# Convolution stage: two GpSimd segment additions and one VectorE segment sum change their places in the round

## The chip, the cores and the metric

The kernel runs on 8 cores of one Trainium2 chip. The metric is the device time of the slowest core in microseconds. Each core runs its engines in parallel, each engine its own list of instructions in order: TensorE (PE in the profile; PEld is its weight load), VectorE (DVE), ScalarE (ACT), GpSimd (POOL) and SyncE (SP, which issues the DMAs here). They order each other by semaphores: an instruction behind an unmet wait holds up everything behind it on its engine.

## What is computed

32 images of 128 channels and 48 x 48 pixels pass two blocks, each with a group norm (32 groups) before it and a residual around it:

```python
x = x + _L0_conv_ref(_gn(x), ...)   # convolution with weights made from the image
x = x + _L1_conv_ref(_gn(x), ...)   # attention over 64 landmarks, with a pseudo-inverse

# in the second block, per image: landmarks are means over segments of 36 pixels
q_land = q.reshape(b, h, m, l, d).mean(axis=3)
k_land = k.reshape(b, h, m, l, d).mean(axis=3)
attn2 = softmax(q_land @ k_land^T)            # 64 x 64 for each of 8 heads
z = attn2^T / (max(col sums) * max(row sums)) # the maxima over all images and heads
```

The start of the pseudo-inverse divides by maxima over all 32 images, so every core computes the first block and the landmark softmax of all 32 images, and the rest for 4 images of its own.

## The kernel before

Three phases stand one behind the other, each a block of five instruction lists: `phase_conv` (to about 366 us), `phase_pinv` and `phase_attention`. The change is in `phase_conv`.

There every engine runs a function `one(t)` for t = -3 to 34, a round. A round works on several images at once, each at another step: image t+3 is loaded and its sums are taken, t+2 gets its statistics and its weights, t+1 is convolved, t gets its residuals, and t-1, t-2 and t-3 go on towards the landmark softmax. The order of each engine's work within a round is written out by hand.

The names that the change and the prediction touch, with their lines:

- POOL. `rstd(t)` (L245) raises the variances to the power -1/2, for image t+2 and for landmarks t-2 together. It waits for `statistics(t)`. `wait(n_xs, t + 3)` then waits for VectorE's scaled weights of image t+2. `image_half(t+3)` (L227) adds the two halves of an image, 128 x 1152. `x1_half_1(b)` (L234) adds the two halves of each of the 64 segments of block output b, 36 pixels to 18; it waits for all four residuals of image b and drains. `x1_half_2(b)` (L240) adds 18 to 9, with a drain ahead. `normalise(t-3)` (L260) scales the softmax, `spread_keys(t-3)` (L254) spreads the keys over heads and waits for ScalarE's `landmarks_out` (L472, tile c_qk). In rounds 0 to 7 a memset (L291) clears a tile that a later phase needs.
- VectorE. `residual(t, k)` (L303) adds bias and input to the convolution's output, four times an image, and counts `resid`. `statistics(t)` (L309 to L314) makes the variances. `maxima(n, k)` (L322) takes the window maxima of an image, in three parts; k = 0 stands ahead of `scale`. `scale(t)` (L330 to L340) waits for `rstd` and writes, among others, the scaled weights c_wcs (L335, counted in `n_xs`) and the scaled landmarks c_xl (L340). `landmark_sums(b)` (L356) adds 9 to 1 per segment, waits for `x1_half_2(b)` and counts `x1_sums`, for which ScalarE's mean waits a round later. `last_sums` (L361) does the whole sum for the last image. `tap_factors` (L346 to L351) follows.
- SP loads image b once the residuals of image b-5 are written.

POOL's order in round t before: `spread_keys(t-3)`, `x1_half_1(t-1)`, `rstd(t)`, wait for `n_xs`, `x1_half_2(t-1)`, `image_half(t+3)`, `normalise(t-3)`, memset.
VectorE's order before: residuals 0 and 1, `statistics(t)`, `maxima(t+3, 0)`, `scale(t)`, score maximum, residuals 2 and 3, `landmark_sums(t-1)`, `tap_factors(t+2)`, softmax factor, `maxima(t+3, 1)` and `(t+3, 2)`.

Of the kernel before, what the change touches and what calls it, by code (L numbers as in the profile page):

```python
# [13 lines left out]
B, C, HH, WW = 32, 128, 48, 48  # L14
# [108 lines left out]
def phase_conv(nc, g):  # L123
# [8 lines left out]
    with ExitStack() as ph:  # L132
# [47 lines left out]
        here = lambda b: 0 <= b < B  # L180
# [10 lines left out]
        def rounds(one):  # L191

            for t in range(-3, B + 3):
                one(t)
# [3 lines left out]
        @block.sync  # L198
        def _(sp):
            def load(b):  # L200
                if b >= XRING:
                    sp.wait_ge(resid, OGR * (b - XRING + 1))
                sp.dma_start(X[:, b % XRING, :], x[b]).then_inc(x_loaded[b % XRING], 16)

            load(0)
            sp.dma_start(K[:], g["consts"]).then_inc(k_loaded, 16)
            sp.dma_start(T[:], g["tables"]).then_inc(t_loaded, 16)
            load(1)
            sp.dma_start(g["W"][:], g["weights"]).then_inc(w_loaded, 16)
            for b in range(2, B):  # L210
                load(b)

        @block.gpsimd
        def _(pool):
            p = nc.gpsimd

            def wait(semaphore, value):

                pool.wait_ge(semaphore, value)
                pool.sem_inc(pool_gate, 1)  # L220

            def image_half(u):

                wait(x_loaded[u % XRING], 16 * (u // XRING + 1))
                if u >= 1:
                    wait(x_mean, u)
                p.tensor_tensor(hx[:], X[:, u % XRING, 0:N // 2], X[:, u % XRING, N // 2:N], ALU.add).then_inc(x_half, 1)  # L227

            def x1_half_1(b):

                wait(resid, OGR * (b + 1))
                p.drain()
                seg = X1[:, b % MINE, :].rearrange("p (m s) -> p m s", s=SEG)
                p.tensor_tensor(sum1[:], seg[:, :, 0:SEG // 2], seg[:, :, SEG // 2:SEG], ALU.add)  # L234

            def x1_half_2(b):
                if b >= 1:
                    wait(x1_sums, b)
                p.drain()
                p.tensor_tensor(sum2[:], sum1[:, :, 0:SEG // 4], sum1[:, :, SEG // 4:SEG // 2], ALU.add).then_inc(x1_half, 1)  # L240

            def rstd(t):

                wait(st_var, turn(t))
                p.tensor_tensor(r2[:], v2[:], mhalf[:], ALU.pow).then_inc(st_rstd, 1)  # L245

            def spread_keys(l):

                wait(l_qk, l + 1)
                if l >= FIRST:  # L250
                    p.tensor_scalar(QL[:, l - FIRST, :], qk[:, 0, :], QSCALE / SEG, 1.0, ALU.mult, ALU.mult)
                    p.tensor_scalar(KL[:, l - FIRST, :], qk[:, 1, :], 1.0 / SEG, 1.0, ALU.mult, ALU.mult)
                    p.drain()
                p.tensor_tensor(kbd[:], qk[:, 1:2, :].to_broadcast([128, NH, LM]),  # L254
                                pmask[:].unsqueeze(2).to_broadcast([128, NH, LM]), ALU.mult).then_inc(l_kbd, 1)

            def normalise(y):

                wait(l_rc, y + 1)
                p.tensor_tensor(XALL[:, y % (2 * MINE), :].rearrange("p (a j) -> p a j", a=PAIRS), ex[:],  # L260
                                RC[:, y, :].unsqueeze(2).to_broadcast([128, PAIRS, LM]), ALU.mult).then_inc(l_xs, 1)

            blocks = (*g["XD"], *g["BD"])
            p.memset(neg[:], -1e30)
            p.memset(mhalf[:], -0.5)
            p.memset(st[:], 0.0)
            p.memset(XS[:], 0.0)
            p.memset(FP[:], 0.0)
            wait(k_loaded, 16)
            p.tensor_scalar(pmask[:], K[:, K_HP:K_HP + NH], 1.0 / (SEG * SEG), 1.0, ALU.mult, ALU.mult)  # L270
            p.drain()
            pool.sem_inc(zeroed, 1)

            def one(t):

                if here(t - 3):
                    spread_keys(t - 3)
                if here(t - 1) and t - 1 < B - 1:
                    x1_half_1(t - 1)
                if here(t + 2) or here(t - 2):  # L280
                    rstd(t)
                if here(t + 2):
                    wait(n_xs, t + 3)
                if here(t - 1) and t - 1 < B - 1:
                    x1_half_2(t - 1)
                if here(t + 3):
                    image_half(t + 3)
                if here(t - 3):
                    normalise(t - 3)
                if 0 <= t < len(blocks):  # L290
                    p.memset(blocks[t][:], 0.0)  # L291

            rounds(one)

        @block.vector
        def _(dve):
            v = nc.vector

            def residual(b, k):

                half, par = k // 2, k % 2
                dve.wait_ge(out_ready, 2 * b + half + 1)
                v.scalar_tensor_tensor(out_rows(X1[:, b % MINE, :], half, par), PS[:, O_BANK + par:O_BANK + par + 3:2, 0:YCOLS].rearrange("p h (i w) -> p h i w", w=WW),  # L303
                                       bias_o[:], out_rows(X[:, b % XRING, :], half, par), ALU.add, ALU.add).then_inc(resid, 1)

            def statistics(t):

                dve.wait_ge(st_ps, turn(t))
                v.tensor_copy(gm2[:], pS[:, 0:2])  # L309
                v.tensor_scalar(gseg[:], pS[:, 1:2], float(SEG), None, ALU.mult)  # L310
                v.drain()
                v.scalar_tensor_tensor(g2[:], pS[:, 0:2], 1.0, gm2[:], ALU.mult, ALU.mult)
                v.drain()
                v.scalar_tensor_tensor(v2[:], pS[:, 2:4], EPS, g2[:], ALU.add, ALU.subtract).then_inc(st_var, 1)  # L314

            def maxima(n, k):

                if k == 0:
                    dve.wait_ge(x_loaded[n % XRING], 16 * (n // XRING + 1))
                side = HH // KK  # L320
                part = X[:, n % XRING, side * WW * k:side * WW * (k + 1)].rearrange("p (r l c) -> p l r c", r=side, l=KK)
                v.tensor_reduce(raw2[:, n % 2, KK * k:KK * (k + 1)], part, axis=AX.XY, op=ALU.max)  # L322
# [30 lines left out]
            def landmark_sums(b):  # L353

                dve.wait_ge(x1_half, b + 1)
                v.tensor_reduce(lsum[:, b % 2, :], sum2[:], axis=AX.X, op=ALU.add).then_inc(x1_sums, 1)  # L356

            def last_sums(b):

                v.drain()  # L360
                v.tensor_reduce(lsum[:, b % 2, :], X1[:, b % MINE, :].rearrange("p (m s) -> p m s", s=SEG), axis=AX.X, op=ALU.add).then_inc(x1_sums, 1)  # L361

            def score_max(l):

                dve.wait_ge(l_sim, l + 1)
                v.tensor_reduce(nmx[:], pL[:, 256:512].rearrange("p (a j) -> p a j", a=PAIRS), axis=AX.X, op=ALU.max, negate=True).then_inc(l_max, 1)  # L366
# [6 lines left out]
            def column_max(j):  # L373

                dve.wait_ge(col_ready, j + 1)
                v.tensor_reduce(RM[:, j:j + 1], pL[:, 256:512], axis=AX.X, op=ALU.max).then_inc(col_max, 1)
# [6 lines left out]
            def one(t):  # L383

                chain = here(t + 2) or here(t - 2)
                if here(t):
                    residual(t, 0)
                    if sums_due(t):
                        column_max(t // 4 - 1)
                    residual(t, 1)  # L390
                if chain:
                    statistics(t)
                if here(t + 3):
                    maxima(t + 3, 0)
                if chain:
                    scale(t)
                if here(t - 3):
                    score_max(t - 3)
                if here(t):
                    residual(t, 2)  # L400
                    residual(t, 3)
                if here(t - 1) and t - 1 < B - 1:
                    landmark_sums(t - 1)
                if t == B - 1:
                    last_sums(t)
                if here(t + 2):
                    tap_factors(t + 2)
                if here(t - 3):
                    softmax_factor(t - 3)
                if here(t + 3):  # L410
                    maxima(t + 3, 1)
                    maxima(t + 3, 2)
                if t == B + 2:
                    column_max(B // 4 - 1)
# [1214 lines left out]
```

## Time and profile before

| what | value |
|---|---|
| median of 3 runs | 841.41 us (840.11 to 842.25) |
| profiled execution | 840.3 us, span of its slowest core 838.5 us |
| spans of the 8 cores | 835.6 to 838.5 us |
| PE busy over the span | 728.4 us, 87% |
| VectorE busy | 620.7 us, 74% |
| ScalarE busy | 587.4 us, 70% |
| POOL busy | 381.7 us, 46% |

All rows are of the slowest core of one profiled execution, in microseconds from the start of its span. A busy share is an average over stages; within the convolution the shares are others than over the span. In a timeline row the bracket gives how long the engine was idle just before, and what released it; "x2" merges two instructions. "Granted clock" is the share of full speed at which TensorE was let run.

### The profile page before, as it was taken

How to read it: one execution, taken by the hardware profiler on the slowest of the kernel's cores; microseconds unless marked ns; L12 is line 12 of the kernel's file. 1: busy time of each engine (PE TensorE's matmuls, PEld its weight loads, DVE VectorE, ACT ScalarE, POOL GpSimd, SP SyncE). 2: the span in 40 equal slices, each digit the busy share in tenths (PEclk: the TensorE clock that was granted, in tenths of full speed). 3: DMA queues.
4: the chain of work that ended last, by engine and by line, in shares of the span. 5: the costliest groups of instructions: out<-in, count | busy, mean ns of one | idle time of the engine just before them, and what ended most of it. 6: DMA issues, size and time to landing. Idle time of an engine off the chain costs nothing. (4 is left out here: it accounts for less than half of the span.)

```text
span 838.5 us, 16451 instructions; the slowest of 8 cores (835.6 to 838.5 us)
## 1 busy us (share of the span) xinstructions
PE 728.4 (87%) x6022; PEld 409.4 (49%) x6022; DVE 620.7 (74%) x1211; ACT 587.4 (70%) x1351; POOL 381.7 (46%) x323
## 2 busy tenths in 40 slices
PE   1998889898989898358977899999999999999996
PEld 0444444444444444238875554446544555446542
DVE  3798889888888887539997474775747584676856
ACT  3799999999999997427977567745667367654541
POOL 3488888888888887427722042002400033002300
PEclk9999999999999999559998999999999999999998
DMA  8333444444333320000002000001000100001001
GB/s 266 135 115 114 117 117 125 125 124 129 118 114 114 114 59 1 1 0 2 2 1 57 1 2 1 0 1 59 1 1 1 48 10 1 1 1 57 1 1 57
DMA packets 8191, 45.97 MB, mean 55 GB/s; under 512 B 688, under 2 KB 2992, under 8 KB 3632
## 3 DMA queue, kind: packets, MB, share of 16 engines
q1 hardware_dynamic: 8112, 44.92, 17.2%
q8 instruction: 49, 0.80, 0.4%
q14 instruction: 30, 0.25, 0.1%
HBM read 40.20 MB, written 4.72 MB: 54 GB/s over the span
## 5 line engine op out<-in xcount | busy, mean ns | idle before, releaser
L553 PE MATMUL PS<-c_FP,c_Wd 128*64 128x288 f32 x768 | 106.5, 411 | 0.7 <-ACT c_FP L454 0.7
L303 DVE SCALAR_TENSOR_TENSOR X<-PS,c_bias_o,c_X 128x576 f32<-128x576 f32 x128 | 98.3, 802 | 1.8 <-PE PS L522 1.8
L1128 DVE TENSOR_REDUCE pm<-PS 128x1 f32<-128x384 f32 x96 | 50.3, 553 | 59.9 <-PE PS L1472 59.6
L322 DVE TENSOR_REDUCE c_raw<-c_X 128x3 f32<-128x768 f32 x96 | 86.9, 929 | 0.2 <-issue 0.2
L227 POOL TENSOR_TENSOR c_hx<-c_X 128x1152 f32<-128x1152 f32 x32 | 84.2, 2633 | 3.8 <-DVE c_wcs L335 3.5
L540 PE MATMUL PS<-c_X,c_wcs 128*32 128x384 f32 (+1 forms) x768 | 78.3, 498 | 1.2 <-ACT c_FP L454 0.5
L1232 ACT ACTIVATE E<-PS 128x384 f32<-128x384 f32 x96 | 45.2, 493 | 43.3 <-PE PS L1404 43.2
L1119 DVE TENSOR_REDUCE M<-PS 128x8 f32<-128x512 f32 x72 | 49.4, 687 | 33.4 <-PE PS L1368 33.1
L1224 ACT ACTIVATE E<-PS 128x512 f32<-128x512 f32 x72 | 43.0, 597 | 43.3 <-PE PS L1344 42.8
L234 POOL TENSOR_TENSOR c_sum<-X 128x1152 f32<-128x1152 f32 x31 | 71.0, 2290 | 4.9 <-issue 4.6
L1098 POOL TENSOR_TENSOR E<-E 128x512 f32<-128x512 f32 x32 | 43.1, 1347 | 66.0 <-ACT E L1224 66.0
L428 ACT ACTIVATE c_junk<-c_X 128x2304 bf16<-128x2304 f32 x32 | 68.8, 2150 | 1.8 <-DMA c_X<-in_x 1.0
L1154 DVE RECIPROCAL rec<-PS 128x384 f32<-128x384 f32 x24 | 61.2, 2549 | 10.7 <-PE PS L1436 10.7
L553 PEld LDWEIGHTS PS<-c_FP,c_Wd 128*64 128x64 f32 x768 | 51.5, 135 | 34.6 <-ACT c_FP L454 3.3
L439 ACT ACTIVATE c_junk<-X 128x2304 bf16<-128x2304 f32 x32 | 67.7, 2116 | 0.0
L454 ACT ACTIVATE c_FP<-PS,c_fb 128x384 f32<-128x384 f32 x96 | 53.6, 605 | 17.4 <-PE PS L540 17.3
L522 PE MATMUL PS<-c_Y,c_T 32*128 32x288 f32 x512 | 56.0, 451 | 1.3 <-DVE X L303 1.3
L1054 POOL TENSOR_TENSOR KBDA<-KL,K 64x256 f32<-64x256 f32 x4 | 2.4, 607 | 118.4 <-PE PS L1404 118.2
L240 POOL TENSOR_TENSOR c_sum<-c_sum 128x576 f32<-128x576 f32 x31 | 40.5, 1307 | 33.4 <-DVE c_wcs L335 33.1
L480 ACT ACTIVATE c_ex<-PS,c_nmx 128x64 f32<-128x64 f32 x128 | 38.4, 313 | 22.8 <-DVE c_nmx L366 22.8
L1344 PE MATMUL PS<-QBDA,kTA 128*128 128x256 f32 x144 | 47.5, 412 | 1.3 <-ACT RES L1240 1.3
L1462 PE MATMUL PS<-XN,W 128*128 128x384 f32 x96 | 43.4, 534 | 5.7 <-ACT VP L1260 2.9
(199 smaller groups left out, 1742.5 us busy)
## 6 DMA issues: line engine op xcount, KB each, us to landing
c_X<-in_x SPq DMA_DIRECT2D x32, 1152.0 KB, 6.3
out<-X SPq DMA_DIRECT2D x3, 1152.0 KB, 4.2
out<-X SPq DMA_DIRECT2D x1, 768.0 KB, 3.3
c_T<-in_tables SPq DMA_DIRECT2D x1, 609.5 KB, 10.7
TM<-in_skew SPq DMA_DIRECT2D x1, 512.0 KB, 6.5
TNP<-in_skew SPq DMA_DIRECT2D x1, 512.0 KB, 7.4
out<-X SPq DMA_DIRECT2D x1, 384.0 KB, 2.3
K<-in_consts SPq DMA_DIRECT2D x1, 377.0 KB, 8.9
```

Source lines behind the costliest of these rows:

```text
L227: p.tensor_tensor(hx[:], X[:, u % XRING, 0:N // 2], X[:, u % XRING, N // 2:N], ALU.add).then_inc(x_half, 1)
L234: p.tensor_tensor(sum1[:], seg[:, :, 0:SEG // 2], seg[:, :, SEG // 2:SEG], ALU.add)
L303: v.scalar_tensor_tensor(out_rows(X1[:, b % MINE, :], half, par), PS[:, O_BANK + par:O_BANK + par + 3:2, 0:YCOLS].rearrange("p h (i w) -> ...
L322: v.tensor_reduce(raw2[:, n % 2, KK * k:KK * (k + 1)], part, axis=AX.XY, op=ALU.max)
L428: a.activation(junk[:, u % 2], src, ACT.Square, scale=N ** -0.5, accum_out=st[:, u % 2, 2:3])
L439: a.activation(junk1[:, b % 2], src, ACT.Square, scale=N ** -0.5, accum_out=st[:, b % 2, 3:4]).then_inc(x1_squared, 1)
L454: a.activation(FP[:, per * c:per * (c + 1), 1:WW + 1], PS[:, f_bank(c), F_COLS[c]].rearrange("p (i w) -> p i w", w=WW), ACT.Relu, bias=fb[ ...
L522: last = mm(PS[:, O_BANK + q, 0:YCOLS], wfz[rows, q, :], Y[rows, b % 2, YCOLS * half:YCOLS * (half + 1)], start=True, stop=True)
L540: last = mm(dst[:, WW * (first - per * c):WW * (last_ - per * c)], wcs[:, m % 2, :], rows[:, r0:r0 + 2 * (last_ - first) - 1:2, :], start= ...
L553: last = mm(PS[64 * h:64 * (h + 1), Y_BANK + half, Y_COLS], Wd[:, m % 2, 64 * dx:64 * (dx + 1)], FP[:, i0:i0 + 2 * per - 1:2, dx:dx + WW], ...
L1128: v.tensor_reduce(pm3[:, p, c:c + 1], PS[:, AUX[bank], 0:CW], axis=AX.X, op=ALU.max).then_inc(aux_free[bank], 1)
L1154: v.reciprocal(rec[:], PS[:, den, 0:CW])
```

## The change

In POOL's round `x1_half_2(t - 1)` moves ahead of `rstd(t)`, where `x1_half_1` stood, and `x1_half_1` is now that of image t, behind `image_half(t + 3)`. In VectorE's round `landmark_sums(t - 1)` moves from behind the last residuals to the place between `statistics(t)` and `maxima(t + 3, 0)`. The functions themselves stay as they are.

```diff
@@ POOL, one(t)
                 if here(t - 3):
                     spread_keys(t - 3)
                 if here(t - 1) and t - 1 < B - 1:
-                    x1_half_1(t - 1)
+                    x1_half_2(t - 1)
                 if here(t + 2) or here(t - 2):
                     rstd(t)
                 if here(t + 2):
                     wait(n_xs, t + 3)
-                if here(t - 1) and t - 1 < B - 1:
-                    x1_half_2(t - 1)
                 if here(t + 3):
                     image_half(t + 3)
+                if here(t) and t < B - 1:
+                    x1_half_1(t)
                 if here(t - 3):
                     normalise(t - 3)
@@ VectorE, one(t)
                 if chain:
                     statistics(t)
+                if here(t - 1) and t - 1 < B - 1:
+                    landmark_sums(t - 1)
                 if here(t + 3):
                     maxima(t + 3, 0)
                 if chain:
                     scale(t)
...
                     residual(t, 3)
-                if here(t - 1) and t - 1 < B - 1:
-                    landmark_sums(t - 1)
                 if t == B - 1:
                     last_sums(t)
```

## Rows read from the trace of the kernel before

**Rows 1.** Stages: interval, its length, busy (instructions) PE, PEld, DVE, ACT, POOL; clock, DMA.

```profile
150.00:200.00 50.00, 44.62 (x498) 22.82 (x498) 44.32 (x115) 46.94 (x115) 41.86 (x31) 1.00 0.39 120
```

**Rows 2.** Waits, 60 to 300 us: who waited for whom, total, times, longest.

```profile
POOL c_sum L240 <- DVE c_wcs L335: 27.5, 24, 1.1
...
DVE c_XS L330 <- POOL c_r L245: 19.5, 24, 1.0
```

**Rows 3.** Timeline, POOL, one round: start, us, engine, line, operation, [idle before <-releaser].

```profile
160.86 0.70 POOL L245 TENSOR_TENSOR c_r<-c_v,c_mhalf 128x2 f32<-128x2 f32 x1
...
162.70 1.30 POOL L240 TENSOR_TENSOR c_sum<-c_sum 128x576 f32<-128x576 f32 x1 [1.14 <-DVE c_wcs L335]
...
163.96 2.64 POOL L227 TENSOR_TENSOR c_hx<-c_X 128x1152 f32<-128x1152 f32 x1
...
166.55 0.62 POOL L260 TENSOR_TENSOR XALL<-c_ex,RC 128x256 f32<-128x256 f32 x1
...
167.49 1.04 POOL L254 TENSOR_TENSOR c_kbd<-c_qk,c_pmask 128x512 f32<-128x512 f32 x1 [0.32 <-ACT c_qk L472]
...
168.69 2.29 POOL L234 TENSOR_TENSOR c_sum<-X 128x1152 f32<-128x1152 f32 x1 [0.16 <-issue]
...
170.94 0.70 POOL L245 TENSOR_TENSOR c_r<-c_v,c_mhalf 128x2 f32<-128x2 f32 x1
```

**Rows 4.** Timeline of the same round, VectorE and ScalarE.

```profile
161.59 0.30 DVE L330 TENSOR_SCALAR c_XS<-c_raw,c_gm,c_r 128x18 f32<-128x18 f32 x1 [0.85 <-POOL c_r L245]
...
162.12 0.23 DVE L335 TENSOR_SCALAR c_wcs<-c_T,c_r 128x32 f32<-128x32 f32 x1
...
162.27 0.31 DVE L340 TENSOR_SCALAR c_xl<-c_lsum,c_gseg,c_r 128x64 f32<-128x64 f32 x1
...
162.82 1.53 DVE L303 SCALAR_TENSOR_TENSOR X<-PS,c_bias_o,c_X 128x576 f32<-128x576 f32 x2
...
164.28 0.74 DVE L356 TENSOR_REDUCE c_lsum<-c_sum 128x64 f32<-128x576 f32 x1
...
164.93 0.15 DVE L346 TENSOR_TENSOR c_fb<-PS,c_T 128x1 f32<-128x1 f32 x1
...
167.01 0.30 ACT L472 COPY c_qk<-PS 128x128 f32<-128x128 f32 x1
...
169.81 0.16 DVE L314 SCALAR_TENSOR_TENSOR c_v<-PS,c_g 128x2 f32<-128x2 f32 x1
...
169.88 0.94 DVE L322 TENSOR_REDUCE c_raw<-c_X 128x3 f32<-128x768 f32 x1
```

**Rows 5.** Timeline, first rounds: VectorE's scaling, POOL's half sum, a waiting segment sum.

```profile
34.23 0.23 DVE L335 TENSOR_SCALAR c_wcs<-c_T,c_r 128x32 f32<-128x32 f32 x1
...
34.84 2.65 POOL L227 TENSOR_TENSOR c_hx<-c_X 128x1152 f32<-128x1152 f32 x1 [1.17 <-DVE c_wcs L335]
...
44.08 0.75 DVE L356 TENSOR_REDUCE c_lsum<-c_sum 128x64 f32<-128x576 f32 x1 [0.16 <-POOL c_sum L240]
```

**Rows 6.** Timeline of POOL in a round that also clears a tile.

```profile
86.14 0.51 POOL L291 MEMSET BD<- 128x512 f32 x1
86.62 1.03 POOL L254 TENSOR_TENSOR c_kbd<-c_qk,c_pmask 128x512 f32<-128x512 f32 x1
```

**Rows 7.** Timeline of the last rounds, POOL and VectorE.

```profile
322.13 0.71 POOL L245 TENSOR_TENSOR c_r<-c_v,c_mhalf 128x2 f32<-128x2 f32 x1
...
332.94 1.30 POOL L240 TENSOR_TENSOR c_sum<-c_sum 128x576 f32<-128x576 f32 x1 [0.16 <-issue]
333.01 1.29 DVE L340 TENSOR_SCALAR c_xl<-c_lsum,c_gseg,c_r 128x64 f32<-128x64 f32 x1
...
345.71 0.73 DVE L356 TENSOR_REDUCE c_lsum<-c_sum 128x64 f32<-128x576 f32 x1
```

**Rows 8.** Stages around the end of the convolution, columns as above.

```profile
335.00:340.00 5.00, 2.33 (x32) 1.61 (x36) 4.10 (x11) 4.16 (x14) 2.55 (x5) 0.89 0.00 0
340.00:345.00 5.00, 2.07 (x12) 0.48 (x8) 2.58 (x7) 0.63 (x5) 3.80 (x3) 0.50 0.01 3
```

## The prediction

> **What bounds the kernel now.** I read the stages first, then the waits, then one round of the timeline.
>
> The stages say where to look. The change lies in the convolution, 38 rounds for 32 images in the first 360 us. Halfway through it PE is busy 44.62 of 50 us, VectorE 44.32, ScalarE 46.94 and POOL 41.86, at a granted clock of 1.00 [rows 1]. No engine is saturated, so a ring of waits must set the round, and the busy shares do not tell which.
>
> The waits name two of its links: over 24 rounds the second segment addition (L240) stands behind VectorE's c_wcs (L335) in every one, 1.1 us each, and VectorE's scaling (L330) behind POOL's power (L245) in every one, 0.8 us on average [rows 2].
>
> The timeline closes the ring. POOL's power starts at 160.86 and again at 170.94: a round is 10.08 us [rows 3]. In between POOL runs the power, 1.14 us of waiting, L240, the image's half sum L227, normalise L260, 0.32 of waiting for ScalarE's c_qk, the key spread L254, 0.16 of draining, and the first segment addition L234, at whose end the power starts at once. The variance for that power was ready earlier: L314 ends at 169.97 [rows 4], so the power stands 0.97 us behind the additions ahead of it. VectorE has one hole a round, the 0.85 before L330. The whole ring is: power, L330, the maximum L366, ScalarE's chain to c_qk (L472 ends 167.31), key spread, L234, power.
>
> **The change part by part.** On POOL it swaps the two additions: L240 now stands behind the key spread and ahead of the power; L234, for the image of the round itself, behind L227. On VectorE landmark_sums (L356) goes from behind the last residuals to the place between statistics and the first window maxima (L322). No instruction is added or removed; no DMA is issued from these lines, and SP's queue keeps its place behind the residuals.
>
> *What is taken away.* Ahead of the power there is then 1.30 (L240) instead of 2.29 (L234), a gain of 0.99 a round for the power itself. L234's new wait, for the last residual, costs nothing in a steady round: the residual pair at 162.82 ends at 164.35 [rows 4], and L227 still runs until 166.60 [rows 3].
>
> *What is added.* L356 waits for L240 of its own round. Before, L240 ran about 0.3 us ahead of it beside the residuals; now L240 is the last thing that POOL does before the power, and what is queued behind the waiting L356 on VectorE is the first maxima and all of the scaling, with c_wcs at its end. POOL waits for c_wcs before L227. So a new ring is closed: L240, L356, L322, scaling, c_wcs, L227, L234, normalise, key spread, L240. The power runs beside L356 and L322 and is off the path.
>
> Let E be the end of L240. All steps are start to start, so that overlaps are in them:
> - E to the start of L356: 0.03, as POOL's power ends at 161.56 and L330 starts at 161.59.
> - L356 to the next VectorE instruction: 164.28 to 164.93, 0.65.
> - L322: 0.94, less the 0.09 by which L356 overlaps its successor, 0.85.
> - L330 to the end of L335: 161.59 to 162.35, 0.76 [rows 4].
> - c_wcs to L227: before, L240 followed it, not L227. In the rounds ahead of the first segment sums L227 does follow it: L335 ends at 34.46, L227 starts at 34.84, 0.38 [rows 5].
> - L227 and a drain: 2.64 + 0.16 = 2.80; L234 to the next: 168.69 to 170.94, 2.25; normalise 0.60 of its 0.62; key spread and a drain: 167.49 to 168.69, 1.20; L240: 1.30 [rows 3].
>
> Sum: 0.03 + 0.65 + 0.85 + 0.76 + 0.38 + 2.80 + 2.25 + 0.60 + 1.20 + 1.30 = 10.82 us against 10.08. The 0.32 wait for c_qk goes, since POOL now comes to the key spread at E + 8.32 and c_qk is ready at about E + 7.25 (L330 at E + 1.53, then 167.31 - 161.59 = 5.72). What is late next is L356 itself: statistics, 8.38 behind L330 before (161.59 to 169.97), would be ready at E + 9.9 and VectorE then idles 0.9 us for L240. The hole is not filled; it moves ahead of the segment sum. That L356 does wait in this way is seen once, at 44.08, where it waited 0.16 for L240 [rows 5].
>
> *Rounds that differ.* Rounds 0 to 7 also clear a tile on POOL, 86.14 to 86.62, 0.48 [rows 6]. Round 0: L227 starts at 34.84 as before, so E of round 1 is 34.84 + 2.80 + 2.25 + 0.48 + 0.16 + 1.30 = 41.83. Round 1 has no normalise and no key spread behind it: 10.82 - 0.60 - 1.04 + 0.48 = 9.66. Round 2 has no normalise: 10.70. Rounds 3 to 7: five of 11.30. Rounds 8 to 28: 21 of 10.82, 227.2. E of round 29 is 41.83 + 9.66 + 10.70 + 56.5 + 227.2 = 345.9. The power of that round starts at 322.13 before [rows 7]; 23.8 us late.
>
> *The tail.* From round 30 on L240 follows the power at once, and L340 beside it takes 1.29 us instead of 0.31: L240 runs 332.94 to 334.24, L340 333.01 to 334.30 [rows 7]. After the change nothing of POOL stands there (L234 waits for the residuals behind L340), so 0.98 comes back in each of rounds 30 and 31. In round 31 the segment sum of 0.73 leaves the chain from residuals to the last sums. Together 2.7; bounds 0 (L234's wait for residuals eats it in these short rounds) and 3.5.
> The Trainium skill (SBUF — State Buffer, "SBUF: two separate sides") says that VectorE in a two-port mode and GpSimd share a port pair that one holds for a whole instruction; the trace agrees, since L340 ends 0.06 after L240. Were the 0.98 not POOL's doing, the sum would be 2.0 larger.
>
> Net: 23.8 - 2.7 = 21.1 us. The profiled execution takes 840.3 (span 838.5), so it would be 861.4; the median of the runs shown is 841.41, 1.1 above it, so the forecast is **862.5 us**. The later stages only start later.
>
> *Bounds.* The moved instructions have no row in their new places. Their drains lie between 0 and 0.38 (the longest gap of a satisfied wait above), the wait before L356 between 0.03 and 0.16. Both drains at 0 make the ring 10.50; a drain 0.2 longer and the longer wait make it 11.1. Over 29 rounds that is -9 and +8 us: 853 to 870.
>
> **The rivals.**
> 1. *Faster: POOL runs ahead.* If L240 ended before statistics, L356 would fill VectorE's hole, and the round would be VectorE's: 8.29 from L330 to L322 (161.59 to 169.88) + 0.65 + 0.85 = 9.79, 0.29 less than 10.08, over 28 rounds 8 us, with the tail 831. For it: POOL's spans are rough, and the power does gain 0.99. Against: between the end of c_wcs (162.35) and that of L314 (169.97) lie 7.62 us, and POOL has 0.38 + 8.15 to do; it would have to be 0.91 shorter. Break-even is 0.74 shorter. Chance 0.05.
> 2. *No change.* The ring happens to come to 10.0 to 10.1, because POOL's instructions beside other neighbours lose those 0.74 us. Nothing shows such a spread between neighbours. 841, chance 0.03.
> 3. *Half the loss.* POOL starts an addition sooner behind a satisfied wait or runs it faster, and the ring is about 10.45: 0.37 x 28 - 2.7 = 8, 850. Chance 0.07.
> 4. *A larger loss.* POOL's additions last longer beside the maxima and tap factors, or ScalarE's chain slides with them, 11.2 or more: 873. Chance 0.04.
> 5. *The clock falls.* PE's work, 9.0 us of a round, would fill 83% of 10.82 instead of 89%. Only in the tail does the clock fall: 0.89 where PE is busy 2.33 of 5 us, 0.50 in the next 5 [rows 8]. At half the clock a round would be up to 18 us, some 200 us more in all. PE's holes would stay near 1 us (a wait for select and one for the statistics), and the clock held at 1.00 beside such holes. Chance 0.01. The Trainium skill (TensorE: Matmul & The Clock Gate, "Part 1: The HAM clock gate") has the array throttled by default and released by activity, which is the same rival; the convolution's rows show it released throughout.
>
> **How the numbers follow.** The forecast has 0.80, on its own bounds 853 to 870, which I keep as the range: outside lie rivals 1, 2 and 5, most of 3, half of 4 and a little of the forecast's own ends, 0.18. A measurement of this kernel tells 0.3%, 2.5 us, from no change. Faster 0.05, within it 0.03, slower 0.80 + 0.07 + 0.04 + 0.01 = 0.92.
>
> **What would show it.** In the changed profile: the power's starts 10.8 us apart; L356 waiting for L240 in nearly every round, 0.5 to 1.2 us; L330 no longer waiting for POOL; POOL before L227 waiting some 2.0 us from the power's end for c_wcs; no wait before L254; L340 of 0.31 in the tail. The forecast is wrong if L356 starts right behind L314, or if the round is set by ScalarE with POOL idle before the key spread.

## The result and the profile after

The changed kernel takes 862.42 us (median of 4 runs, 862.10 to 862.71) against 841.44 before: ratio 1.0251, 95% interval 1.0233 to 1.0269. Its profiled execution took 862.14 us, the span of its slowest core is 860.4 (before 838.5), the spans of the eight cores lie between 856.9 and 860.4. Medians and ratios here leave out executions in which one die ran several per cent longer at a lower granted clock (with them, two versions below have the medians 841.3 and 844.9 that the expectations quote).

The stage first, columns as in [rows 1]: all four engines are less busy than before, at the same granted clock. No row shown below is more than 0.02 us longer than its counterpart in [rows 3] and [rows 4]; the engines wait more.

```profile
200.00:250.00 50.00, 41.34 (x460) 19.83 (x454) 40.84 (x107) 43.62 (x107) 40.04 (x29) 1.00 0.34 120
```

The waits, 60 to 300 us (who waited for whom, total, times, longest), which answer to [rows 2]:

```profile
POOL c_hx L227 <- DVE c_wcs L335: 44.1, 22, 2.3
...
DVE c_lsum L356 <- POOL c_sum L240: 19.0, 18, 1.9
...
DVE RM L376 <- PE PS L611: 7.0, 5, 1.6
```

VectorE's scaling (L330) has left the list, and L356 has taken its place with about the same total, 19.0 instead of 19.5. POOL's wait for c_wcs, now ahead of L227, has become 2.0 us a round instead of 1.1. The third row is new, and the prediction does not have it: in every fourth round VectorE takes a column maximum (L376) of sums that TensorE makes (L611).

One round of POOL, which answers to [rows 3]:

```profile
162.31 1.31 POOL L240 TENSOR_TENSOR c_sum<-c_sum 128x576 f32<-128x576 f32 x1 [0.16 <-issue]
163.56 0.71 POOL L245 TENSOR_TENSOR c_r<-c_v,c_mhalf 128x2 f32<-128x2 f32 x1
...
166.31 2.64 POOL L227 TENSOR_TENSOR c_hx<-c_X 128x1152 f32<-128x1152 f32 x1 [2.03 <-DVE c_wcs L335]
...
169.10 2.31 POOL L234 TENSOR_TENSOR c_sum<-X 128x1152 f32<-128x1152 f32 x1 [0.16 <-DVE RC L371]
...
171.35 0.63 POOL L260 TENSOR_TENSOR XALL<-c_ex,RC 128x256 f32<-128x256 f32 x1
...
171.92 1.06 POOL L254 TENSOR_TENSOR c_kbd<-c_qk,c_pmask 128x512 f32<-128x512 f32 x1
...
174.39 0.69 POOL L245 TENSOR_TENSOR c_r<-c_v,c_mhalf 128x2 f32<-128x2 f32 x1
```

And of VectorE and ScalarE in the same round, which answers to [rows 4]:

```profile
162.57 0.16 DVE L314 SCALAR_TENSOR_TENSOR c_v<-PS,c_g 128x2 f32<-128x2 f32 x1
...
163.65 0.75 DVE L356 TENSOR_REDUCE c_lsum<-c_sum 128x64 f32<-128x576 f32 x1 [0.93 <-POOL c_sum L240]
164.32 0.94 DVE L322 TENSOR_REDUCE c_raw<-c_X 128x3 f32<-128x768 f32 x1
165.18 0.29 DVE L330 TENSOR_SCALAR c_XS<-c_raw,c_gm,c_r 128x18 f32<-128x18 f32 x1
...
165.71 0.23 DVE L335 TENSOR_SCALAR c_wcs<-c_T,c_r 128x32 f32<-128x32 f32 x1
...
170.59 0.30 ACT L472 COPY c_qk<-PS 128x128 f32<-128x128 f32 x1
```

Read the two together. The variance is ready at 162.73 (L314), and VectorE has nothing to wait for but L240, which ends at 163.62; L356 starts at 163.65, then come the maxima and the scaling, c_wcs ends at 165.94, and only then may POOL start L227, at 166.31, 2.0 us after its power ended. From power to power it is 174.39 - 163.56 = 10.83 us.

The tail: the starts of the power in rounds 29 to 32, first in the changed kernel, then the last three of the kernel before, whose first is in [rows 7]; and the scaled landmarks L340 (fewest, median and most nanoseconds of 32).

```profile
347.96 0.71 POOL L245 TENSOR_TENSOR c_r<-c_v,c_mhalf 128x2 f32<-128x2 f32 x1
356.98 0.71 POOL L245 TENSOR_TENSOR c_r<-c_v,c_mhalf 128x2 f32<-128x2 f32 x1
366.34 0.71 POOL L245 TENSOR_TENSOR c_r<-c_v,c_mhalf 128x2 f32<-128x2 f32 x1
374.78 0.70 POOL L245 TENSOR_TENSOR c_r<-c_v,c_mhalf 128x2 f32<-128x2 f32 x1
...
L340 DVE TENSOR_SCALAR c_xl<-c_lsum,c_gseg,c_r x32: 304/308/314, 55.2 to 382.2; 128x64 f32<-128x64 f32 x32
```

```profile
332.08 0.70 POOL L245 TENSOR_TENSOR c_r<-c_v,c_mhalf 128x2 f32<-128x2 f32 x1
341.82 0.71 POOL L245 TENSOR_TENSOR c_r<-c_v,c_mhalf 128x2 f32<-128x2 f32 x1
351.75 0.70 POOL L245 TENSOR_TENSOR c_r<-c_v,c_mhalf 128x2 f32<-128x2 f32 x1
```

**Where the 21.9 us of the span are.** The power of round 0 starts at 34.38 instead of 32.97, 1.4 late; this start scatters between cores (31.1 to 34.4 after, 31.1 to 33.2 before). On this core TensorE was still slow just ahead of it: the step before round 0 takes 10.16 us instead of 8.18, and the twelve matmuls of L553 in it take 3.15 us (from 25.27) where the kernel before took 1.69 (from 25.78). From round 0 to round 29 it takes 313.6 us instead of 289.2: 24.4 more. From round 29 to round 32, 26.8 instead of 29.6: 2.8 less. Behind that, 1.1 less. 1.4 + 24.4 - 2.8 - 1.1 = 21.9.

### The profile page after: what moved, and what is told of

It is laid out like the page before. It is cut to its first block and busy times, and to the rows that moved or that the text cites. A ratio compares the mean times of both kernels' runs of the same rounds, so it can differ in the third digit from the quotient of the medians.

```text
span 860.4 us, 16451 instructions; the slowest of 8 cores (856.9 to 860.4 us)
## 1 busy us (share of the span) xinstructions
PE 729.9 (85%) x6022; PEld 404.2 (47%) x6022; DVE 619.3 (72%) x1211; ACT 588.2 (68%) x1351; POOL 382.1 (44%) x323
## 5 line engine op out<-in xcount | busy, mean ns | idle before, releaser
L227 POOL TENSOR_TENSOR c_hx<-c_X 128x1152 f32<-128x1152 f32 x32 | 84.3, 2633 | 60.1 <-DVE c_wcs L335 59.9
L553 PE MATMUL PS<-c_FP,c_Wd 128*64 128x288 f32 x768 | 108.3, 416 | 0.7 <-ACT c_FP L454 0.7
L322 DVE TENSOR_REDUCE c_raw<-c_X 128x3 f32<-128x768 f32 x96 | 86.9, 929 | 0.0
L234 POOL TENSOR_TENSOR c_sum<-X 128x1152 f32<-128x1152 f32 x31 | 71.3, 2299 | 10.2 <-DVE RC L371 6.2
L1154 DVE RECIPROCAL rec<-PS 128x384 f32<-128x384 f32 x24 | 61.2, 2549 | 10.7 <-PE PS L1436 10.7
L553 PEld LDWEIGHTS PS<-c_FP,c_Wd 128*64 128x64 f32 x768 | 52.1, 137 | 35.3 <-ACT c_FP L454 3.4
L1192 DVE TENSOR_TENSOR E<-E 128x512 f32<-128x512 f32 x32 | 44.6, 1394 | 2.9
```

Source lines behind the costliest of these rows:

```text
L553: last = mm(PS[64 * h:64 * (h + 1), Y_BANK + half, Y_COLS], Wd[:, m % 2, 64 * dx:64 * (dx + 1)], FP[:, i0:i0 + 2 * per - 1:2, dx:dx + WW], ...
L1154: v.reciprocal(rec[:], PS[:, den, 0:CW])
```

## The experiments

Theory (ring): the loss is the closed chain L240, L356, first maxima, scaling, c_wcs, L227, L234, normalise, key spread, L240. Rival (order): POOL's new order costs by itself, because normalise and the key spread come later in the round and their readers wait. VectorE's move alone is no version that can run: in the kernel before, L240 stands behind POOL's wait for the scaled weights, so an L356 ahead of the scaling would wait for L240 without end.

**POOL's order alone.**

```diff
-                if here(t - 1) and t - 1 < B - 1:
-                    landmark_sums(t - 1)
                 if here(t + 3):
                     maxima(t + 3, 0)
...
                     residual(t, 3)
+                if here(t - 1) and t - 1 < B - 1:
+                    landmark_sums(t - 1)
```

> POOL's new order as in the changed kernel, but VectorE's landmark_sums back behind the last residuals. Ring theory (the loss is the ring L240, L356, L322, scaling, c_wcs, L227, L234, normalise, key spread): L356 no longer stands ahead of the scaling, so the ring falls apart and POOL's own ring stays, from power to power 0.73 + 0.76 + 0.38 + 2.80 + 2.25 + 0.60 + 1.20 + 1.26 = 9.98 us a round; rounds 1 to 3 some 1 us and the five rounds that clear a tile 0.27 each later than before, tail about 2 less: 839 to 841 us. L356 waits for nothing, L330 waits for the power again. Order theory (POOL's new order itself costs, because normalise and key spread come later and their readers wait): stays at 860 to 863.

Measured 840.97 us, ratio 0.9991 (0.9981 to 1.0001), no change against the kernel before. The 21 us are gone with one statement of VectorE. The powers of two ordinary rounds and VectorE's waits:

```profile
195.34 0.69 POOL L245 TENSOR_TENSOR c_r<-c_v,c_mhalf 128x2 f32<-128x2 f32 x1
205.31 0.70 POOL L245 TENSOR_TENSOR c_r<-c_v,c_mhalf 128x2 f32<-128x2 f32 x1
```

```profile
DVE c_XS L330 <- POOL c_r L245: 15.6, 20, 1.2
```

A round is 9.97 us, 9.98 was expected, and L330 waits for the power again. The order theory falls as the cause of the loss. But the total is at the upper end of what was expected: every fourth round is 10.2 to 10.6, one of them 11.3 on the slowest core, with TensorE's clock at 0.50 in it.

**The sum behind the first maxima.**

```diff
-                if here(t - 1) and t - 1 < B - 1:
-                    landmark_sums(t - 1)
                 if here(t + 3):
                     maxima(t + 3, 0)
+                if here(t - 1) and t - 1 < B - 1:
+                    landmark_sums(t - 1)
```

> The changed kernel with landmark_sums one place later: behind the first window maxima, still ahead of the scaling. Ring theory: the maxima (0.85) run while L240 does and leave the ring, the rest of it stays: 0.03 + 0.65 + 0.76 + 0.38 + 2.80 + 2.25 + 0.60 + 1.20 + 1.30 = 9.97 us a round, total 838 to 841; L356 then waits about 0.1 us or nothing. If the price is the wait for L240 ahead of the scaling as such, whatever is queued behind it: 860 to 863, and so also by the order theory.

Measured 844.63 us, ratio 1.0040 (1.0025 to 1.0055). L356 still reads L240 of its own round ahead of the scaling, yet nearly all of the loss is gone; so the price was not for reading L240 there, but for the maxima that stood behind the wait. In an ordinary round:

```profile
165.45 1.30 POOL L240 TENSOR_TENSOR c_sum<-c_sum 128x576 f32<-128x576 f32 x1 [0.16 <-issue]
...
165.78 0.94 DVE L322 TENSOR_REDUCE c_raw<-c_X 128x3 f32<-128x768 f32 x1
...
166.78 0.75 DVE L356 TENSOR_REDUCE c_lsum<-c_sum 128x64 f32<-128x576 f32 x1
167.45 0.29 DVE L330 TENSOR_SCALAR c_XS<-c_raw,c_gm,c_r 128x18 f32<-128x18 f32 x1
```

The maxima run while L240 does, L356 starts 0.03 after L240's end at 166.75, and the round is 9.96 (9.97 expected). The total missed its range (838 to 841) by 4 us: of four rounds two take more, 10.2 to 10.7 and 10.5, and on each core one round has TensorE's clock at 0.50.

**One more instruction behind the wait, and the same move in the kernel before.**

```diff
                 if here(t + 3):
                     maxima(t + 3, 0)
+                    maxima(t + 3, 1)
...
                 if here(t + 3):
-                    maxima(t + 3, 1)
                     maxima(t + 3, 2)
```

> The changed kernel with the second window maxima moved up behind the first, ahead of the scaling: nothing is added, one more instruction of 0.93 us stands behind the waiting L356. Ring theory: each round with a new image gets the 0.85 that one of these takes start to start, 10.82 + 0.85 = 11.67 us, over rounds 1 to 28 24 us: 884 to 888. If VectorE's total work, ScalarE's chain or POOL's order sets the round: 860 to 864, as VectorE's work is the same.

> The same move of the second window maxima in the kernel before. Ring theory: there VectorE waits 0.85 us for the power at this place, so the 0.85 fits in, and the round stays at 10.08: 840 to 843, L330's wait falls to 0.0 to 0.1. If everything that stands ahead of the scaling is paid for in any order: 24 us more, 865.

Measured 888.86 us (ratio 1.0567, 1.0550 to 1.0583) in the changed kernel: 26 us for one instruction of 0.93 us a round that was there before, only later in the round. In the kernel before: 844.39 us (1.0035, 1.0021 to 1.0048). First the changed kernel with the move, two powers; then the kernel before with it, two powers and its scaling:

```profile
234.96 0.71 POOL L245 TENSOR_TENSOR c_r<-c_v,c_mhalf 128x2 f32<-128x2 f32 x1
246.63 0.71 POOL L245 TENSOR_TENSOR c_r<-c_v,c_mhalf 128x2 f32<-128x2 f32 x1
```

```profile
205.29 0.70 POOL L245 TENSOR_TENSOR c_r<-c_v,c_mhalf 128x2 f32<-128x2 f32 x1
215.37 0.71 POOL L245 TENSOR_TENSOR c_r<-c_v,c_mhalf 128x2 f32<-128x2 f32 x1
...
185.85 0.29 DVE L330 TENSOR_SCALAR c_XS<-c_raw,c_gm,c_r 128x18 f32<-128x18 f32 x1
```

11.67 us a round against 11.67 expected, and 10.08 against 10.08; L330 does not wait any more, since the second maxima fill its hole to the end. In an ordinary round the same move costs 0.85 in one kernel and nothing in the other, which a ring through this place explains and none of the rivals does. Both totals are 1 to 1.5 us above their ranges: with the move the changed kernel takes 12.0 to 13.0 in the fourth rounds, the longest of them with the clock at 0.50, and the kernel before 10.2 in every fourth and 1.3 us more over rounds 1 and 2.

**The column sums.** In the versions of the changed kernel the excess sits around rounds 11, 15, 19, ..., where VectorE has a column maximum (L376) between its first two residuals; it reads TensorE's column sums (L611), and those wait for normalise, which now stands behind L234. A version moves both:

```diff
@@ TensorE
-                if here(t) and sums_due(t):
-                    column_sums(t // 4 - 1)
...
                     group_stats(t)
+                if here(t) and sums_due(t):
+                    column_sums(t // 4 - 1)
@@ VectorE
-                    if sums_due(t):
-                        column_max(t // 4 - 1)
...
                     statistics(t)
+                if here(t) and sums_due(t):
+                    column_max(t // 4 - 1)
```

In the changed kernel itself, in the version with the sum behind the maxima, and in the one with POOL's order alone:

> The changed kernel, but in every fourth round TensorE's column sums stand behind the statistics' matmuls instead of ahead of them, and VectorE's column maximum behind statistics: they wait for normalise, which the change put behind L234, and now hold up nothing that statistics needs. In the changed kernel VectorE waits 1.3 to 1.8 us for them in each such round, mostly in the time it would wait for L240. If the ring through L240 sets these rounds too: 861 to 862.5 us, the power's starts 10.8 apart in them as well, at most 0.3 of scatter. If the column sums are a large part of the loss (seven rounds, 1.5 us each): 852 to 855.

> The version with landmark_sums behind the first maxima (844.9 us, 10.5 instead of 9.96 us in two of four rounds) with the same move of the column sums. If the column sums make these rounds long: all rounds 9.96 to 10.2, two times 0.5 saved in five to six groups of four, 839.5 to 841. If something else does: 844 to 845.

> The version with POOL's new order and landmark_sums back behind the residuals (841.3 us), with the column sums later and nothing else. It parts what the version without a second addition (833.3) owes to either. If the column sums cost 0.25 to 0.6 in each fourth round there: 837 to 839.5, rounds 9.95 all through, and the rest of the way to 833.3 (4 to 6 us) is POOL's 1.42 a round less. If all of it was the column sums: 833 to 834. If nothing of it: 841.

Measured: the changed kernel 862.21 us (ratio 1.0243, 1.0224 to 1.0262), no change against its own 862.42; the other two 839.33 (0.9976, 0.9960 to 0.9991; 0.2 under its range) instead of 844.63, and 838.88 (0.9965, 0.9951 to 0.9979) instead of 840.97. So the wait for the column sums cost the changed kernel nothing that can be measured, because its ring covered it, and costs 2.1 to 5.3 us as soon as the ring is gone; the lower clock is part of that, for in the profiles of these three versions no round of the convolution shows it. The power of the changed kernel with the column sums later, from round 14 to round 15, a round with column sums:

```profile
185.53 0.69 POOL L245 TENSOR_TENSOR c_r<-c_v,c_mhalf 128x2 f32<-128x2 f32 x1
196.33 0.70 POOL L245 TENSOR_TENSOR c_r<-c_v,c_mhalf 128x2 f32<-128x2 f32 x1
```

10.80, where the changed kernel had 11.08 and then 10.54.

**The change without its ring.** L240 right behind L234, for the same image:

```diff
-                if here(t - 1) and t - 1 < B - 1:
-                    x1_half_2(t - 1)
                 if here(t + 2) or here(t - 2):
                     rstd(t)
...
                     x1_half_1(t)
+                    x1_half_2(t)
                 if here(t - 3):
                     normalise(t - 3)
```

> What the change was to do, without its ring: the second segment addition L240 stands right behind the first, for the same image, one drain between, so it ends 1.6 us ahead of the power; VectorE's landmark_sums stays between statistics and the first maxima; column sums later as in the other two. Ring theory: L356 then waits for nothing, and POOL's ring is 0.73 + 0.76 + 0.38 + 2.80 + 2.25 + 0.16 + 1.26 + 0.58 + 1.04 = 9.96; VectorE's own, 8.29 + 0.65 + 0.85 = 9.79, stays under it: 838 to 841. If filling VectorE's hole delays the scaling by the whole 0.65: 10.6 a round, 856 to 860.

Measured 846.60 us, ratio 1.0059 (1.0043 to 1.0075): a miss, slower than the kernel before. Ordinary rounds are 9.92 to 9.98 as expected, and L356 hardly waits. But normalise and the key spread are later still by L240, so the column sums of round 11 wait again, even in their later place, and behind that wait TensorE works at half the clock. On the slowest core: TensorE's rows (the last merges eight matmuls that take 0.85 us in the round before), and the stage with its clock, 0.54.

```profile
143.66 0.65 PE L610 MATMUL PS<-XALL,K 128*32 128x256 f32 x8 [0.97 <-POOL XALL L260]
...
144.12 1.46 PE L539 MATMUL PS<-c_X,c_wcs 128*32 128x384 f32 x8
```

```profile
144.00:146.00 2.00, 2.00 (x20) 0.69 (x16) 1.63 (x3) 0.35 (x1) 1.27 (x2) 0.54 0.00 0
```

That the miss of 6 us is wholly of these rounds is read from their lengths (11.2, 10.4, 10.9, 11.3, ... against 9.95), not tried. Most of it is the waiting itself: rounds 0 to 29 take 297.3 us on this core and 295.1 on core 4, whose clock stays at 1.00 there, against 289.5 in the version with POOL's order alone and the column sums later.

**POOL's own ring made shorter.** If POOL's ring of 9.95 us bounds the round once the loss is undone, a shorter ring must show in the time. One addition less on POOL, twice the elements for VectorE, L356 behind the last residuals, column sums later:

```diff
-                if here(t - 1) and t - 1 < B - 1:
-                    x1_half_2(t - 1)
...
-                v.tensor_reduce(lsum[:, b % 2, :], sum2[:], axis=AX.X, op=ALU.add)
+                v.tensor_reduce(lsum[:, b % 2, :], sum1[:], axis=AX.X, op=ALU.add)
```

x1_half_1 then counts x1_half itself and waits for the sum of the image before it.

> POOL's ring of 9.95 us made shorter: no second segment addition at all. POOL adds 36 pixels to 18 behind the half sum, and VectorE's landmark_sums, behind the last residuals, sums 18 instead of 9 (twice the elements of a sum of 0.74: about 1.35). Column sums later. POOL's ring loses 1.42, to 8.5, and is no longer the bound; VectorE's chain from scaling to statistics gets 0.45 to 0.6 longer (tap factors wait), 8.38 + 0.5 + 0.24 + 0.70 + 0.03 = 9.85 us a round: 831 to 837. If POOL's ring is not what bounds the version with landmark_sums back behind the residuals (841.3): 841 or, by the longer sum in each of 31 rounds, up to 18 more.

Measured 833.31 us, ratio 0.9899 (0.9883 to 0.9915): 1.0% under the kernel before. Against 838.88 with both additions it is the second addition that brings 5.6 us. Lines are shifted by some in this kernel (the power is L241, the sum L350). Its stage, its sum, and two powers:

```profile
200.00:250.00 50.00, 45.78 (x510) 23.22 (x508) 48.11 (x119) 47.21 (x117) 36.60 (x26) 1.00 0.33 120
```

```profile
L350 DVE TENSOR_REDUCE c_lsum<-c_sum 128x64 f32<-128x1152 f32 x20 | 26.8, 1342 | 0.0
```

```profile
199.86 0.70 POOL L241 TENSOR_TENSOR c_r<-c_v,c_mhalf 128x2 f32<-128x2 f32 x1 [0.92 <-DVE c_v L308]
209.64 0.70 POOL L241 TENSOR_TENSOR c_r<-c_v,c_mhalf 128x2 f32<-128x2 f32 x1 [0.92 <-DVE c_v L308]
```

9.78 us a round; POOL waits 0.92 for the variance and is not the bound any more, and VectorE is busy 48.11 of 50 us.

## Why the prediction was right, and where it was not

- **The ring.** It named L240, L356, L322, scaling, L227 and gave 10.82 us; the trace has 10.79 to 10.85 in ordinary rounds (those of 8 to 28 away from the column sums). L356 starts 0.03 behind L240, L227 0.37 behind c_wcs, L234 2.79 behind L227, as taken from rows of other places. The experiments show the ring rather than argue it: taking L356 out, taking the maxima out from behind it, and putting one more behind it gave 9.97, 9.96 and 11.67 for 9.98, 9.97 and 11.67.
- **What is late next.** Statistics at E + 9.9 with 0.9 us of waiting for L240: measured 0.93. c_qk at E + 7.25: 170.89 - 163.62 = 7.27.
- **Rounds that differ.** 9.66, 10.70 and five of 11.30: measured 9.70, 10.72 and 11.27 to 11.30. From round 0 to round 29 the prediction has 345.9 - 32.97 = 312.9, the trace 313.6; three late starts of L227, 0.3 us each (last section), are of that size.
- **The tail: right sum, wrong parts.** 2.7 was forecast and 2.8 measured. But the working gave 0.98 to each of rounds 30 and 31 and 0.73 more to 31. The trace gives 0.93 to the step from round 29 (9.95 to 9.02), which was not priced at all: there too L240 instead of L234 stands ahead of the next power, and no maxima stand in the ring. Round 30 gives only 0.38 (9.74 to 9.36), as L234 waits for the residuals there; that eats most of the 0.98. Round 31 gives 1.49 (9.93 to 8.44). L340 itself did what was said, 0.314 us at most.
- **A reader that was left out.** The prediction followed normalise to the key spread and not to the column sums, which also read it. VectorE's maximum waited 12.2 us in 8 times, before 2.0 in one. TensorE's holes, which the prediction kept near 1 us, became 1.2 to 1.5 us at the column sums. The omission cost the forecast nothing, for the ring was longer. Of the later expectations that take the ring away, the first came out at the upper end of its range and the second 4 us above it; the last missed by 6 us although it moved the column sums.
- **The clock.** The prediction had TensorE's clock held at 1.00 in the convolution. On cores 0, 1, 4 and 7 no round is longer than 11.4 us; on cores 2, 3, 5 and 6 one or two rounds with column sums take 11.8 to 12.1, and in each of these six the clock is at 0.50 for a while. TensorE's column sums in one of them and three stages, core 2:

```profile
190.74 1.08 PE L611 MATMUL PS<-XALL,K 128*32 128x256 f32 x8 [1.20 <-POOL XALL L260]
```

```profile
190.00:191.00 1.00, 0.26 (x4) 0.20 (x8) 0.14 (x1) 1.00 (x5) 1.00 (x3) 0.78 1.00 415
191.00:192.00 1.00, 1.00 (x12) 0.40 (x8) 0.11 (x1) 0.48 (x2) 0.84 (x2) 0.50 0.11 34
192.00:193.00 1.00, 1.00 (x16) 0.32 (x12) 1.00 (x2) 0.00 (x0) 1.00 (x1) 0.50 0.00 0
```

TensorE waited 1.20 us for normalise, and the clock stood at 0.50, the lower of its two levels (1.2 GHz of 2.4), in the 2 us behind; the same matmuls take 0.64 us on core 4 and 1.08 here. The round is 11.86 instead of 11.08. A round of 12.14 on core 3 shows the clock at 0.50 in the same place, behind a wait of 1.49 us. Rival 5 thus had the right mechanism in the wrong size: single rounds, not the stage.
- **The total.** 862.5 against 862.42 is closer than the steps are: 1.4 us of a late start on the slowest core and 0.7 in the rounds on one side, 1.1 us less behind the convolution on the other, were in no term. The forecast also set the median 1.1 above the profiled execution, as in the kernel before; here it is 0.3 above, and the profiled execution 0.7 above its forecast (862.14 against 861.4). That these cancel to 0.1 is luck.

## What to carry to other kernels

Before an instruction that waits is moved up on an in-order engine, write down what then stands behind it, and follow that until it comes back to what it waits for: what lies on that circle is paid for every round if no other circle is longer, whatever the busy shares say. A hole in front of a wait is filled for nothing by work whose inputs are there when the hole begins: the second window maxima fitted into it at no cost in ordinary rounds, while the sum that had to wait for another engine took its place and brought its successors along. And list all readers of what is moved back, on every engine, also of those that read it only in some rounds.

## What was not expected of the hardware

- TensorE's clock fell to 0.50 within the convolution, where TensorE of core 2 is busy 43.02 of 50 us (150 to 200 us), at the end of one wait of 1.20 us (above), and was back at 1.00 from 194 us on. On core 4 the same wait of 1.19 us in the same round left it at 1.00, and so did longer ones four rounds earlier, 1.49 us on core 2 and 1.46 on core 4. The length of the one wait does not decide it; what does stays open.
- POOL's L227 starts 0.66 to 0.68 behind c_wcs instead of 0.37 in rounds 10, 18 and 26 of the changed kernel, so that the next power comes 0.3 later; versions with POOL's new order and column sums later show such a round of 10.25 once in eight, on all cores. The kernel before shows no such round. What it is stays open.
